# Two attention layers with MoE on one core: maxima of the first query half finished a whole group ahead, another order in the projection stage, and products of ones in the score steps

### Which function is being tuned?

```
for which in ("a", "b"):
    h = layernorm(x)
    q, k, v = (h @ W.T for W in (Wq, Wk, Wv))      # 16 heads of 16
    q, k = rope(q), rope(k)
    scores = where(causal, q @ k.T / sqrt(16), -inf)
    x = x + (softmax(scores) @ v) @ Wo.T
    h = layernorm(x)
    x = x + moe(h)      # softmax gate, top 2 of 16 experts, and a shared expert
```

### What was edited?

It does three things.

- The schedule of pass 1 in chunk 0: 36 units in place of 28 come ahead of the first step of pass 2, eight of group 1's in place of four ahead of the first turn, every later group of chunk 0 has its maxima complete when the group before begins, and the turn moves from step 2 to step 1. GpSimd splits the maxima ahead of the causal selects of that step.
- The order in the projection stage: ScalarE copies the first four v tiles in one piece, ahead of the middle part of pair 0; VectorE takes the rest of pair 0 earlier, and starts pass 1 before the rests and lows of pairs 2 and 3, which it deals out among its first 16 units; TensorE makes the last four v tiles ahead of pass 1, not among its units.
- In each of the 16 steps of chunk 0 TensorE multiplies ones by ones seven times (128 x 128 by 128 columns, bf16) into a bank that nothing reads at that time.

```diff
--- before.py
+++ after.py
@@ -58,14 +58,14 @@
 DIAGONALS = CT
 
 
-MAX_DONE = [1, 5]
-MAX_TURN = [2, 6]
+MAX_DONE = [0, 5]
+MAX_TURN = [1, 6]
 
 
 UNITS = CT * GH
 LAYER_UNITS = NA * UNITS
-EARLY = UNITS + 12
-EARLIEST = 4
+EARLY = 2 * UNITS + 4
+EARLIEST = 8
 PV_LAG = 2
 AHEAD = 8
 FEATS = 3
@@ -116,7 +116,7 @@
 
 def units_until(n):
 
-    knots = [(0, EARLY)] + [(WORK[STEPS.index((a, MAX_DONE[a // NG]))], (a + 2) * UNITS) for a in range(NA - 1)]
+    knots = [(0, EARLY)] + [(WORK[STEPS.index((a, MAX_DONE[a // NG]))], (a + 2) * UNITS) for a in range(1, NA - 1)]
     keys = np.interp(WORK[n], [k[0] for k in knots], [KEYS[k[1]] for k in knots])
     return int(np.searchsorted(KEYS, keys - 0.5))
 
@@ -610,9 +610,9 @@
                 split_max(l, 0)
                 store_max(l, 0)
                 for a, s in STEPS:
-                    causal(l, a, s)
                     if s == MAX_DONE[a // NG] and a + 1 < NA:
                         split_max(l, a + 1)
+                    causal(l, a, s)
                     if s == MAX_TURN[a // NG] and a + 1 < NA:
                         store_max(l, a + 1)
                     if (l, a, s) == (0, 1, 0):
@@ -738,24 +738,21 @@
                 for t in range(CT):
                     copy_side_xT(l, t)
                 high(l, 0)
-                copy_v(l, 0)
-                copy_v(l, 1)
-                middle(l, 0)
-                copy_v(l, 2)
-                copy_v(l, 3)
-                high(l, 1)
+                for t in range(CT):
+                    copy_v(l, t)
                 copy_side_xT(l, 4)
                 copy_side_xT(l, 5)
-                middle(l, 1)
+                middle(l, 0)
                 copy_side_xT(l, 6)
                 copy_side_xT(l, 7)
+                high(l, 1)
+                middle(l, 1)
                 high(l, 2)
+                for t in range(CT, NT):
+                    copy_v(l, t)
+                high(l, 3)
                 middle(l, 2)
-                high(l, 3)
-                copy_v(l, 4)
                 middle(l, 3)
-                for t in range(5, NT):
-                    copy_v(l, t)
                 copy_max(l, 0)
                 for a, s in STEPS:
                     if s == MAX_TURN[a // NG] and a + 1 < NA:
@@ -1044,23 +1041,29 @@
                 normalize(2 * l, 4)
                 normalize(2 * l, 5)
                 rope_products(l, 1)
+                rest(l, 0)
                 normalize(2 * l, 6)
                 normalize(2 * l, 7)
-                rest(l, 0)
                 low(l, 0)
                 rest(l, 1)
                 low(l, 1)
                 rope_products(l, 2)
                 rope_products(l, 3)
-                rest(l, 2)
-                low(l, 2)
-                rest(l, 3)
                 if l == 0:
                     dve.wait_ge(mask_ready, 1)
-                for w in range(4):
+                for w in range(0, 4):
+                    pass1_unit(l, w)
+                rest(l, 2)
+                for w in range(4, 8):
+                    pass1_unit(l, w)
+                low(l, 2)
+                for w in range(8, 12):
+                    pass1_unit(l, w)
+                rest(l, 3)
+                for w in range(12, UNITS):
                     pass1_unit(l, w)
                 low(l, 3)
-                for w in range(4, EARLY):
+                for w in range(UNITS, EARLY):
                     pass1_unit(l, w)
                 for a, s in STEPS:
                     for w in step_units(a, s):
@@ -1360,10 +1363,10 @@
                 product_qk(l, 3)
 
 
+                for t in range(CT, NT):
+                    side_v(l, t)
                 for w in range(UNITS):
                     pass1_unit(l, w)
-                    if w % CT == CT - 1:
-                        side_v(l, CT + w // CT)
                 for w in range(UNITS, UNITS + EARLIEST):
                     pass1_unit(l, w)
                 pe.wait_ge(rope_mul, (l + 1) * 2 * PAIRS)
@@ -1384,6 +1387,8 @@
                         pass1_unit(l, w)
                     if a == NA - 1 and 1 <= s <= 4:
                         shared_early(l, s, 0)
+                    if a < NG:
+                        keep_clock(3, 7)
                     pass2(l, a, s, 1)
                     if n >= PV_LAG:
                         products_v(l, *STEPS[n - PV_LAG])
@@ -1396,6 +1401,8 @@
                     for w in quarter(units, 3):
                         pass1_unit(l, w)
                     first_chunk(l, a, s)
+                    if a < NG:
+                        keep_clock(4, 7)
                 for n in range(NS - PV_LAG, NS):
                     products_v(l, *STEPS[n])
```

### What did one profiled run look like?

The page is one execution under the profiler, slowest core; times in us unless marked ns, Lnnn a source line. Parts: engine busy times, 40 slices in busy tenths (PEclk is TensorE's granted clock), DMA queues, the critical chain, the costliest instruction groups (busy, mean ns, idle before and its releaser), DMA issues. The chain is left out here.

```text
span 655.7 us, 8716 instructions
## 1 busy us (share of the span) xinstructions
PE 531.2 (81%) x2717; PEld 254.6 (39%) x2717; DVE 349.0 (53%) x909; ACT 285.1 (43%) x626; POOL 203.0 (31%) x403
## 2 busy tenths in 40 slices
PE   7657778788998988899884567777899989779993
PEld 4323222233332244477642232222333422536773
DVE  3767456576781047222486863565786700672226
ACT  3322453456767643253012234534667676323320
POOL 5331332222312113575331212322213211236740
PEclk7787676799999998899975876877999999989998
DMA  7267230000321463222503760000003413702325
GB/s 265 72 214 222 74 129 2 0 2 10 109 86 31 133 180 116 64 87 73 162 17 108 228 201 29 1 2 2 1 21 97 116 43 91 223 8 80 104 70 192
DMA packets 44838, 60.06 MB, mean 92 GB/s; under 512 B 6718, under 2 KB 38302, under 8 KB 44793
## 3 DMA queue, kind: packets, MB, share of 16 engines
q1 hardware_dynamic: 40936, 50.63, 24.9%
q0 software_dynamic: 3584, 8.36, 4.0%
q10 hardware_dynamic: 272, 0.52, 0.2%
HBM read 43.57 MB, written 15.73 MB: 90 GB/s over the span
## 5 line engine op out<-in xcount | busy, mean ns | idle before, releaser
L914 DVE CUSTOM_DVE_ANT_0 dump<-banks,mask 128x256 bf16<-128x256 f32 (+7 forms) x256 | 181.2, 755 | 100.8 <-PE banks L1186 93.5
L698 ACT ACTIVATE probs<-banks 128x512 f32<-128x512 f32 (+3 forms) x384 | 177.3, 489 | 121.1 <-PE banks L1208 117.1
L1208 PE MATMUL banks<-arena 99*128 99x512 bf16 (+3 forms) x384 | 124.8, 356 | 20.6 <-DMA arena<-shift_T 6.7
L1186 PE MATMUL banks<-arena 96*128 96x512 bf16 (+3 forms) x384 | 107.4, 373 | 31.1 <-DVE rowmax L914 27.6
L555 POOL TENSOR_SCALAR_AFFINE_SELECT probs<-probs 128x256 f32<-128x256 f32 x128 | 52.1, 407 | 190.8 <-ACT probs L698 190.7
L1208 PEld LDWEIGHTS banks<-arena 99*128 99x128 bf16 x384 | 37.6, 103 | 137.3 <-ACT probs L698 84.2
L1221 PE MATMUL banks<-probs,arena 128*17 128x512 f32 (+3 forms) x768 | 90.5, 546 | 0.3
L1186 PEld LDWEIGHTS banks<-arena 96*128 96x128 bf16 x384 | 36.7, 106 | 71.8 <-DVE rowmax L914 46.8
L1494 PE MATMUL banks<-arena,work_all 128*128 128x352 f32 x128 | 43.3, 461 | 0.5 <-ACT work_all L807 0.5
L923 DVE RECIPROCAL recip<-banks 128x16 f32<-128x16 f32 x16 | 4.1, 255 | 72.9 <-PE banks L1228 72.9
L1110 DVE TENSOR_TENSOR probs<-work_all,banks 128x176 f32<-128x176 f32 x32 | 10.8, 338 | 58.7 <-ACT work_all L814 58.7
(11 more groups left out here) (132 smaller groups left out, 646.6 us busy)
## 6 DMA issues: line engine op xcount, KB each, us to landing
arena<-wgu_dram SPq DMA_DIRECT2D x32, 352.0 KB
part_dram<-parts_all SPq DMA_DIRECT2D x24, 256.0 KB, 2.7
arena<-part_dram SPq DMA_DIRECT2D x32, 192.0 KB, 3.0
arena<-wdown_dram SPq DMA_DIRECT2D x32, 176.0 KB
arena<-part_dram SPq DMA_DIRECT2D x32, 128.0 KB, 2.8
probs<-y_dram SPq DMA_DIRECT2D x16, 256.0 KB, 5.0
arena<-part_dram SPq DMA_DIRECT2D x32, 64.0 KB, 2.6
y_dram<-work_all SPq DMA_DIRECT2D x8, 256.0 KB, 3.1
```

Of the source, the lines that this page charges most:

```text
L698: nc.scalar.activation(probs(n, j)[:, 0, 0:width], bank(step_bank(u))[:, 0:width], ACT.Exp, scale=HD ** -0.5).then_inc(s2_read, 1)
L914: nc.vector.tensor_tensor_reduce(out=dump[:, n % 2, 0:keys], in0=span(l, w), in1=mask[:, S - keys:S], scale=1.0, scalar=NEG, op0=ALU.add, ...
L1186: last = nc.tensor.matmul(span(l, w)[:, first:first + width], qk_st[0:SR, g, 0, c, j, t % CT * P:(t % CT + 1) * P], qk_st[0:SR, g, 1, firs ...
L1208: nc.tensor.matmul(bank(step_bank(u))[:, 0:width], qk_st[0:SA, g, 1, kt // CT, j, kt % CT * P:(kt % CT + 1) * P], qk_st[0:SA, g, 0, c, j, ...
```

### What were the times without the change?

| | before |
|---|---|
| median of three runs | 656.6 us |
| the profiled execution | 657.42 us, its span 655.7 us |
| TensorE matmuls busy (share of the span) | 531.2 us (81%) |
| VectorE busy | 349.0 us (53%) |
| ScalarE busy | 285.1 us (43%) |
| GpSimd busy | 203.0 us (31%) |
| mean granted TensorE clock | 0.884 of full speed |

### What was expected?

No single engine was taken to bound chunk 0: TensorE's low clock for about half the time and the chain at group changes set the pace. Terms summed to -10.5 us a layer, 8 kept, 16 for two: 640 us, range 630 to 652.

### What happened to the run time?

Change in run time: -6.3%.

The changed kernel takes 616.28 us (613.84 to 616.55, 4 runs) against 657.28 us for the kernel before in the same session: ratio 0.937, 95% interval 0.9339 to 0.94, so 41 us faster. The prediction was 640 us with a range of 630 to 652: the direction was right, the size was not. The two profiled executions took 657.42 and 613.84 us; the latter is the fastest of its four.

The account below looks back on a forecast made before the run.

Parts of the forecast that it names:

- Which stretch: Chunk 0 of layer 0 taken as 40.8 us, TensorE busy 30.8 us at granted clock 0.75; layer 1 the same.
- the prediction's own sum: Per layer: -8.5 - 3 - 3 - 5 + 9 = -10.5 us, from waits, earlier start, units, clock and ones.
- The waits removed: Chunk 0: TensorE's waits for split maxima, 5.5 us, and their DMA, 3.0 us, vanish with maxima a group ahead; 8.5 us a layer.
- What a wait costs: Chunk 0: removed waits for the split and the DMA entered at their own length, 8.5 us a layer.
- The products of ones: Chunk 0: 112 a layer cost 9 us in the sum; lifting the clock from 0.75 to 0.9 saves 5 us.
- The start of chunk 0: Chunk 0 begins 3 us earlier, as projection waits go but 8 more units and displaced rests must fit ahead.
- The waits that the prediction named: Projection stage: TensorE's 4.0 us for a v copy goes, and most of pass 1's 5.4 us for VectorE.
- The units taken out: Chunk 0: eight units of pass 1 leave its steps, about 3 us a layer.
- The discount: Of 10.5 us a layer 8 are kept, as removed waits uncover those for ScalarE's exponentials; 16 us for two layers.

### Why was the prediction right in direction and wrong in size?

The main cause of the 41 us is GpSimd's order; it is worth about half of them. At each change of group GpSimd splits the next group's row maxima into three parts, TensorE turns (transposes) them, ScalarE copies them and a DMA stores them. In the kernel before, GpSimd came to that split only after the causal selects of the same step, and these waited for ScalarE's exponentials. So TensorE, done with the step, waited 1.2 to 2.2 us at each change of group in chunk 0 of both layers, 7.5 us a layer, and its clock was low for about half of the chunk (0.73 and 0.77 granted). With the split moved ahead of the selects and nothing else changed, the kernel took 635.2 us in place of 656.5; with the changed kernel's selects put first again it took 638.8 us in place of 616.3. That is 21 and 22.5 us for one moved line.

The rest: with the maxima complete a group ahead, the turn a step earlier and the products of ones added as well, the kernel took 623.4 us, 12 us less than with the split moved alone, and the new order of the projection stage took it to 616.3 us, another 7.

In the points below chunk 0 is counted from its first shifted scores to ScalarE's copy of its last result, which comes two steps of chunk 1 later.

- **Which stretch.** The prediction took 40.8 us of layer 0 (63.8 to 104.6 us) for all of chunk 0, and a like stretch of layer 1. That stretch holds ten of the chunk's 16 steps; up to ScalarE's copy of the last result, at 139.2 us, the chunk takes 75.4 us, and 76.0 in layer 1. Every term read from that stretch was therefore too small from the start. This is the first step that failed, and the one that explains most of the size: the prediction's own sum over the whole chunk (waits of 7.5 and 3.2 us, and 59.5 us of TensorE work that shrinks by 11.2 when the clock goes from 0.73 to 0.9) gives 10.7 + 3 + 3 + 11.2 - 9 = 18.9 us a layer, an estimate, in place of 10.5. That this comes near the measured 21.8 is in part luck: it gives the lift of the clock to the products of ones, which did not bring it, and counts one wait twice.
- **The waits removed.** Forecast 5.5 us for the split and 3.0 us for the DMA, 8.5 us a layer. They did go, but the size was off for the reason above: the whole of chunk 0 has 7.5 + 3.2 us in layer 0, and 1.6 us more for the copy that the sum left out. All but 0.2 us of the 12.3 us went. Of those for the DMA 2.2 us stand ahead of the chunk's first score, so the sum counted them twice, here and in the earlier start. And the wait for the split went for another reason than the one named (last point).
- **What a wait costs.** The sum counted a wait at its own length. With the changed kernel's selects first again there are 6.4 and 6.2 us of waits for the split more in the two chunks 0, and the chunks last 13.6 and 9.1 us longer: the clock is 0.81 in place of 0.95 and 0.84 in place of 0.90, and in layer 0 TensorE's same matmuls are busy 60.0 us in place of 51.3. A wait that lowers the clock is paid about 2.1 and 1.5 times here. The Trainium skill, page "TensorE: Matmul & The Clock Gate", section "What's actually happening", says that the throttled clock is the default and that activity releases it; these runs agree, at 0.73 in chunk 0 of layer 0 before and 0.91 in the changed kernel without its products of ones, where TensorE has hardly any wait for the turn.
- **The products of ones.** Forecast: they lift the clock to 0.9, which saves 5 us a layer, and they cost 9. The clock did go to 0.95 and 0.90, but the forecast named the wrong cause: without them it was 0.91 and 0.81 and the kernel took 615.9 us, the same time. The lift that carries weight, from 0.73 to 0.91 and from 0.77 to 0.81, comes with the removed waits: without the ones TensorE is busy 48.1 us in chunk 0 of layer 0 in place of 59.5. The ones were busy 11.5 and 12.3 us, and the other matmuls shrank by 8.4 and 11.6 us. Their net worth in the changed kernel is nothing that can be measured. Added to the kernel before alone they brought 5 us (652.0 us, ratio 0.9877 to 0.9943), 2 of them in the two chunks 0.
- **The start of chunk 0.** Forecast 3 us earlier a layer; it was 5.0 and 3.9 us. The projection order is the main reason: with the old order back the chunk of layer 0 began 6.0 us later and the kernel took 623.4 us, so the order is worth 7 us over both layers. The waits that the prediction named changed otherwise than it said: in layer 0, up to chunk 0, TensorE's 4.0 us behind a v copy are 0.3 us, but it now waits 1.4 us at the same line for VectorE's normalized tokens (4.5 us in layer 1); pass 1's longest wait for row maxima is 1.3 us in place of 5.4, but there are 11 of them in place of 5, together 6.9 us in place of 6.6. A part of the earlier start may not be the order's: with only the ones added, in code unchanged up to there, the chunks began 1.4 and 1.9 us sooner too.
- **The units taken out.** Forecast 3 us a layer for eight units of pass 1 that the steps no longer hold. By the kernel's own schedule the 16 steps hold 52 units in place of 58, as two more of chunk 1's come into them, and VectorE, which reads the maxima, is busy 40.3 us in place of 41.5 in layer 0. No run shows 3 us for it by itself.
- **The discount.** The sum said 10.5 us a layer and 8 were kept, on the ground that removed waits would uncover others. They hardly did: in layer 0 TensorE's waits for row maxima in chunk 0 grew from 3.7 to 5.4 us, and no other grew by over a microsecond. The measured gain is 21.8 us a layer by the two spans.
- **GpSimd's order was not seen.** The diff swaps two calls on GpSimd, and the prediction does not speak of it: it credits the earlier maxima with the whole removal. They alone do nothing for the waits for the split: with the ones and the new projection order in place, those waits in chunk 0 of layer 0 were 6.4 us with early maxima and the selects first, and 6.3 us with the old maxima and the selects first. The Trainium skill, page "PSUM — Partial Sum Buffer", section "Engine vs sequencer instructions", calls the queues of ScalarE, VectorE and GpSimd strictly first in, first out. The trace agrees: with the selects first in the changed kernel, a split whose last maximum had been read by 87.3 us began at 92.9 us, right behind a select that had waited 3.1 us for ScalarE.

By parts of the change, added one after the other to the kernel before: the ones 5 us (652.0), the projection order 8.5 us (643.5), the schedule with the swap 27 us (616.3). Taken out of the changed kernel one at a time, the ones are worth nothing (615.9) and the order 7 us (623.4). So the worth of a part depends on what else is in place.

### What carries over to other kernels?

- Look at what stands ahead of a critical small operation in its engine's queue, not only at when its inputs are ready. A chain that gates TensorE should come before work that itself waits for a later stage, even if that work is short (0.4 us here).
- Remove the wait before buying clock with filler products. Here the clock of the stage rose from 0.73 to 0.91 (0.77 to 0.81 in layer 1) with the waits gone and no filler, and the fillers then cost what they returned.
- Mark the ends of a stage by its own last instruction before reading totals from a window; here a wrong end hid six of 16 steps. And look whether a wait in such a total stands ahead of the stage's first instruction.

### What did the runs show of the hardware that was not expected?

In chunk 0 of layer 0, before, the turns stand 13 to 22 us apart. Waits of 1.2 to 2.2 us for the split at each of them, with those for the DMA, go with a clock that is 0.73 on the mean of the chunk, so at 1.2 GHz for about half of it. In the timeline before, TensorE waits 1.97 us ahead of the turn at 125.4 us, and the windows on either side of it are these:

```profile
120.00:125.00 5.00, 2.92 (x20) 1.00 (x20) 4.45 (x10) 2.33 (x5) 2.09 (x7) 1.00 0.00 0
125.00:130.00 5.00, 4.22 (x19) 1.36 (x20) 0.17 (x1) 1.62 (x4) 0.70 (x3) 0.51 0.00 0
```

The clock falls after a stretch in which TensorE was busy 2.92 of 5 us, and is at 0.51, so 1.2 GHz for nearly all of the time, while it is busy 4.22 of the next 5. Products of ones on either side of such waits did not prevent it: in the changed kernel with its selects first, which has the ones and the waits, the mean clock of chunk 0 was 0.81 and 0.84.
